# Summing the 16 states of a selective scan: a third adding DMA and four VectorE steps in place of six

## What was changed

A third DMA, issued by GpSimd in slot 15, adds the second half of quad 2 onto its first half. VectorE halves quad 3, adds the half of quad 2 to it, adds the two rows that are left and then xc * D: four steps, all in slot 1 of the next round, behind the x3T subtraction. GpSimd's product with zs goes to slot 1 and VectorE's x1 addition to slot 3. The two older adding DMAs are issued ahead of the product of their slot instead of behind it. GpSimd adds b2 in slot 0 instead of slot 11 (but for the first unit). TensorE does the experts' products ahead of the others in slot 2 of every round. Renamed semaphores, at their definition, are left out below.

```diff
@@ -192,7 +192,7 @@
             sem("ehid_mm"), sem("silu_done"), sem("eout_mm"), sem("ym_done"), sem("acc_done"))
         stored = sem("stored")
         crow_done, crow_stored = sem("crow_done"), sem("crow_stored")
-        quad_added = [sem("quad_added0"), sem("quad_added1")]
+        quad_added = [sem("quad_added0"), sem("quad_added1"), sem("half_added")]
         C_loaded = [sem(f"C_loaded{q}") for q in range(4)]
         crows = nc.dram_tensor("crows", (2, NS, T), FP32, kind="Internal").ap()
 
@@ -270,7 +270,7 @@
                         if b >= 1 and q < 2:
                             sp.wait_ge(quad_added[q], 16 * b)
                         elif b >= 1:
-                            sp.wait_ge(ysum_done, 2 * (b - 1) + q - 1)
+                            sp.wait_ge(fold_done if q == 2 else ysum_done, b)
                         sp.dma_start(hC[:, 4 * q:4 * q + 4, 0:length(b)],
                                      crows[b % 2:b % 2 + 1, 4 * q:4 * q + 4, 0:length(b)].broadcast_to([P, 4, length(b)])).then_inc(C_loaded[q], 16)
                 b = i - 3
@@ -455,7 +455,7 @@
                     b, m = state_at(st, n + 2)
                     if b is not None:
                         broadcast_B(b, m)
-                    if st[SCAN] is None and n == 2:
+                    if n == 2:
                         experts(st, n)
                     for k, (name, slots, stage, *_) in enumerate(turns):
                         for part, slot in enumerate(slots):
@@ -464,7 +464,7 @@
                                 if part == 0:
                                     wait_bank(i, k)
                                 product(st, name, b, part)
-                    if not (st[SCAN] is None and n == 2):
+                    if n != 2:
                         experts(st, n)
 
             rounds(body)
@@ -558,7 +558,7 @@
                     if front is not None and n == 2:
                         act.wait_ge(conv_mm, front + 1)
                         if front >= 2:
-                            act.wait_ge(ysum_done, 2 * front - 3)
+                            act.wait_ge(ysum_done, front - 1)
                             act.wait_ge(u_done, front - 1)
                             act.wait_ge(delta_mm, front - 1)
                             act.wait_ge(bc_mm, front - 1)
@@ -672,31 +672,20 @@
                 dve.wait_ge(B_mm, b * NS + n + 1)
                 nc.vector.tensor_tensor(wide(B_bank(b, n), b), of(u, b), wide(B_bank(b, n), b), ALU.mult).then_inc(dBx_done, 1)
 
-            SUM_AT = 15
-
-            def sum_pairs(b, q):
-                a = 4 * q
-                dve.wait_ge(hC_done, b * NS + 4 * q + 4)
-                if q == 2:
-                    dve.wait_ge(quad_added[1], 16 * (b + 1))
-                nc.vector.tensor_tensor(hC[:, a:a + 2, 0:length(b)], hC[:, a:a + 2, 0:length(b)], hC[:, a + 2:a + 4, 0:length(b)], ALU.add).then_inc(quad_done, 1)
-
-            def sum_quad(b, q):
-                a = 4 * q
-                dve.wait_ge(quad_done, 2 * b + q - 1)
-                nc.vector.tensor_tensor(hC[:, a, 0:length(b)], hC[:, a, 0:length(b)], hC[:, a + 1, 0:length(b)], ALU.add).then_inc(quarter_done, 1)
-
-            def sum_total(b, q):
-                dve.wait_ge(quarter_done, 2 * b + q - 1)
-                if q == 2:
-                    if b >= 1:
-                        dve.wait_ge(out_mm, b)
-                    nc.vector.scalar_tensor_tensor(out=wide(ysum, b), in0=of(xc, b), scalar=vec[:, V_D:V_D + 1],
-                                                   in1=hC[:, 4 * q, 0:length(b)], op0=ALU.mult, op1=ALU.add).then_inc(ysum_done, 1)
-                else:
-                    dve.wait_ge(ysum_done, 2 * b + q - 2)
-                    nc.vector.tensor_tensor(wide(ysum, b), wide(ysum, b), hC[:, 4 * q, 0:length(b)],
-                                            ALU.add).then_inc(ysum_done, 1)
+            def sum_states(b):
+                nt = length(b)
+                dve.wait_ge(hC_done, b * NS + NS)
+                nc.vector.tensor_tensor(hC[:, 12:14, 0:nt], hC[:, 12:14, 0:nt], hC[:, 14:16, 0:nt], ALU.add).then_inc(last_done, 1)
+                dve.wait_ge(last_done, b + 1)
+                dve.wait_ge(quad_added[2], 16 * (b + 1))
+                nc.vector.tensor_tensor(hC[:, 12:14, 0:nt], hC[:, 12:14, 0:nt], hC[:, 8:10, 0:nt], ALU.add).then_inc(fold_done, 1)
+                dve.wait_ge(fold_done, b + 1)
+                nc.vector.tensor_tensor(hC[:, 12, 0:nt], hC[:, 12, 0:nt], hC[:, 13, 0:nt], ALU.add).then_inc(pair_done, 1)
+                dve.wait_ge(pair_done, b + 1)
+                if b >= 1:
+                    dve.wait_ge(out_mm, b)
+                nc.vector.scalar_tensor_tensor(out=wide(ysum, b), in0=of(xc, b), scalar=vec[:, V_D:V_D + 1],
+                                               in1=hC[:, 12, 0:nt], op0=ALU.mult, op1=ALU.add).then_inc(ysum_done, 1)
 
             def router_head(b):
                 dve.wait_ge(router_mm, b + 1)
@@ -762,6 +751,11 @@
                         drive(b, m)
 
                     if middle is not None and n == 3:
+                        dve.wait_ge(out_mm, middle + 1)
+                        if middle >= 1:
+                            dve.wait_ge(xx_done, middle)
+                            dve.wait_ge(norm_done[2], middle)
+                        nc.vector.tensor_tensor(wide(x1, middle), of(xa, middle), wide(pG[BANK["out"]], middle), ALU.add).then_inc(x1_done, 1)
                         dve.wait_ge(x1_done, middle + 1)
                         statistics(2, middle, wide(x1, middle))
                     if norms is not None and n == 4:
@@ -791,22 +785,12 @@
                     for b, e in experts_at(WEIGH_AT, n, st):
                         if e not in ACT_WEIGHS:
                             weigh(b, e)
-                    if n == 0 and middle is not None:
-                        sum_quad(middle, 2)
-                        sum_total(middle, 2)
-                        sum_pairs(middle, 3)
-                        sum_quad(middle, 3)
-                        sum_total(middle, 3)
                     if n == 1 and expert is not None:
                         dve.wait_ge(x3hi_done, expert + 1)
                         nc.vector.tensor_tensor(wide(x3T[1], expert), wide(pG[BANK["t3"]], expert), wide(x3T[0], expert).bitcast(FP32),
                                                 ALU.subtract).then_inc(x3T_done, 1)
-                    if n == 2 and middle is not None:
-                        dve.wait_ge(out_mm, middle + 1)
-                        if middle >= 1:
-                            dve.wait_ge(xx_done, middle)
-                            dve.wait_ge(norm_done[2], middle)
-                        nc.vector.tensor_tensor(wide(x1, middle), of(xa, middle), wide(pG[BANK["out"]], middle), ALU.add).then_inc(x1_done, 1)
+                    if n == 1 and middle is not None:
+                        sum_states(middle)
                     if n == 4:
                         if expert is not None:
                             router_head(expert)
@@ -848,8 +832,6 @@
                         nc.vector.tensor_tensor(xu(middle), xu(middle), wide(pG[BANK["ffn"]], middle), ALU.add).then_inc(res_done, 1)
                         dve.wait_ge(res_done, middle + 1)
                         statistics(3, middle, xu(middle))
-                    if scan is not None and n == SUM_AT:
-                        sum_pairs(scan, 2)
             rounds(body)
 
 
@@ -885,6 +867,17 @@
                 st = stages(i)
                 norms, front, scan, middle = st[NORMS], st[FRONT], st[SCAN], st[MIDDLE]
                 for n in range(NS):
+                    if scan is not None and n in (8, 12):
+                        k = n // 4 - 2
+                        pool.wait_ge(hC_done, scan * NS + n)
+                        if k == 1:
+                            pool.wait_ge(quad_added[0], 16 * (scan + 1))
+                        nc.gpsimd.dma_start(hC[:, n - 4:n, 0:length(scan)], hC[:, n - 8:n - 4, 0:length(scan)],
+                                            accum_op=ALU.add).then_inc(quad_added[k], 16)
+                    if scan is not None and n == 15:
+                        pool.wait_ge(quad_added[1], 16 * (scan + 1))
+                        nc.gpsimd.dma_start(hC[:, 8:10, 0:length(scan)], hC[:, 10:12, 0:length(scan)],
+                                            accum_op=ALU.add).then_inc(quad_added[2], 16)
                     if scan is not None:
                         pool.wait_ge(scan_done, scan * NS + n + 1)
                         if n % 4 == 0:
@@ -893,21 +886,7 @@
                             nc.gpsimd.tensor_copy(carry[:, n:n + 1], hs[:, n % R_H, length(scan) - 1:length(scan)])
                         nc.gpsimd.tensor_tensor(hC[:, n, 0:length(scan)], hs[:, n % R_H, 0:length(scan)], hC[:, n, 0:length(scan)],
                                                 ALU.mult).then_inc(hC_done, 1)
-                        if n in (8, 12):
-
```

(24 more changed lines are left out.)

## The computation

```python
x = L0_attn_x                                            # (8, 512, 128)
x = x + attn(layernorm(x))                               # a Mamba block with its FFN
x = x + moe(layernorm(x))                                # 8 experts, top 2, all computed

# in attn: the selective scan, D_STATE = 16
def step(h, inp):
    dA_t, dBx_t, C_t = inp
    h = h * dA_t + dBx_t
    y = jnp.einsum('bdn,bn->bd', h, C_t)                 # sum over the 16 states
    return (h, y)
_, ys = jax.lax.scan(step, h0, (dA, dBx, Cmat))
y = ys + xc * D_param
y = y * silu(z)
x = x + einsum(y, out_proj_w)
h = relu(layernorm(x) @ w1.T + b1)
x = x + h @ w2.T + b2
```

## The kernel as it stood

| | |
|---|---|
| time, median of 3 runs | 556.86 us (554.97 to 557.25) |
| the profiled execution | 556.06 us, span 554.3 us |
| busy share of the span: PE, DVE, ACT, POOL | 78%, 76%, 74%, 73% |
| chain that ended last | POOL 52%, issue 21%, PE 9%, DVE 8%, DMA 6% |
| issue of one adding DMA on POOL (L902, at 301.96) | 0.79 us |
| adding DMA of 512 KB, issue to landing (median) | 5.1 us |
| adding of b2 on POOL (L917, at 299.46) | 1.27 us |
| a halving of 128x1024 on DVE (L682, at 315.71) | 1.22 us |
| scan 2 of the next unit on DVE (L778) starts | 321.20 us |

### One profiled run, no edit

How to read it: one execution, slowest core, us unless ns; L and a number is a source line. 1 busy time by engine, 2 the same in 40 slices (tenths; PEclk the granted TensorE clock), 3 DMA queues, 4 the chain that set the end, 5 groups by cost and what they waited for, 6 DMA issues and landing times.

```text
span 554.3 us, 7914 instructions
## 1 busy us (share of the span) xinstructions
PE 432.5 (78%) x2465; PEld 335.4 (61%) x2465; DVE 423.7 (76%) x745; ACT 410.3 (74%) x788; POOL 405.4 (73%) x445
## 2 busy tenths in 40 slices
PE   1726445657579988989889988977897998998986
PEld 0414124225356876677757775866676786887876
DVE  2067988987977799797989799979998887855420
ACT  4498862868199867986798859885977878975663
POOL 3354984788487978796898688878987797786433
PEclk9957557689689999998999989999999999999999
DMA  7661167046504560345215530554154134231000
GB/s 210 201 263 44 31 176 247 4 96 162 200 1 89 142 229 2 78 124 189 88 41 143 170 126 8 147 158 165 22 134 135 37 79 115 76 57 22 20 11 11
DMA packets 20411, 58.89 MB, mean 106 GB/s; under 512 B 2033, under 2 KB 13345, under 8 KB 14737
## 3 DMA queue, kind: packets, MB, share of 16 engines
q1 hardware_dynamic: 16240, 41.60, 21.6%
q0 software_dynamic: 4128, 16.78, 15.2%
HBM read 39.24 MB, written 2.36 MB: 75 GB/s over the span
## 4 chain that ended last, share of the span: by engine, by line
POOL 52%; issue 21%; PE 9%; DVE 8%; DMA 6%; ACT 3%; SPq 1%; POOLq 0%; DVEq 0%; ACTq 0%
POOL hC L894 23%; POOL xs L882 11%; DMA hC<-hC 5%; POOL rstd L872 4%; PE pO L440 3%; PE pG L380 2%; DVE hs L778 2%; POOL hC L902 2%; POOL delta L935 2%; PE pH L430 2%; POOL reld L931 2%; POOL xs L909 1%; POOL ysum L906 1%; POOL vare L869 1%; POOL xs L917 1%
## 5 line engine op out<-in xcount | busy, mean ns | idle before, releaser
L894 POOL TENSOR_TENSOR hC<-hs,hC 128x512 f32<-128x512 f32 (+1 forms) x144 | 173.9, 1233 | 51.6 <-DVE hs L778 51.3
L778 DVE TENSOR_TENSOR_SCAN hs<-dA,pBC 128x512 f32<-128x512 f32 (+1 forms) x128 | 146.0, 1141 | 0.2
L440 PEld LDWEIGHTS pO<-m2w,hm 128*128 128x128 f32 x1024 | 122.2, 192 | 13.2 <-issue 12.1
L440 PE MATMUL pO<-m2w,hm 128*128 128x128 f32 x1024 | 127.2, 276 | 2.3 <-ACT ym L519 1.9
L430 PE MATMUL pH<-x3T,m1wp 128*128 128x512 f32 (+1 forms) x432 | 116.5, 407 | 15.8 <-ACT hm L615 15.7
L882 POOL TENSOR_TENSOR xs<-xs,ym 128x512 f32<-128x512 f32 (+1 forms) x72 | 88.5, 1229 | 34.2 <-ACT ym L519 27.0
L673 DVE TENSOR_TENSOR pBC<-u,pBC 128x512 f32<-128x512 f32 (+1 forms) x144 | 89.8, 624 | 15.7 <-PE pBC L412 15.3
L430 PEld LDWEIGHTS pH<-x3T,m1wp 128*128 128x128 f32 x432 | 76.9, 198 | 36.1 <-ACT hm L615 19.5
L412 PE MATMUL pBC<-bc,sel 96*128 96x512 bf16 (+1 forms) x144 | 57.7, 402 | 47.5 <-DVE hs L778 47.4
L499 ACT ACTIVATE dA<-delta,negA 128x512 f32<-128x512 f32 (+1 forms) x144 | 84.8, 663 | 0.1
L615 ACT ACTIVATE hm<-pH 128x512 f32<-128x512 f32 (+1 forms) x144 | 71.9, 548 | 12.4 <-PE pH L430 11.5
(11 more groups left out here) (101 smaller groups left out, 692.2 us busy)
## 6 DMA issues: line engine op xcount, KB each, us to landing
hC<-crows SPq DMA_DIRECT2D x28, 1024.0 KB, 4.7
hC<-hC POOLq DMA_DIRECT2D x14, 1024.0 KB, 6.9
hC<-crows SPq DMA_DIRECT2D x8, 512.0 KB, 3.9
hC<-hC POOLq DMA_DIRECT2D x4, 512.0 KB, 5.1
out<-xs SPq DMA_DIRECT2D x7, 256.0 KB, 5.2
hid<-in_moe_w SPq DMA_DIRECT2D x1, 1024.0 KB, 6.3
m2w<-in_moe_w SPq DMA_DIRECT2D x1, 1024.0 KB, 8.3
ym<-in_conv_rows SPq DMA_DIRECT2D x1, 512.0 KB
```

The costliest lines, as they stand in the source:

```text
L440: last = nc.tensor.matmul(tok(pO, j), hm[:, (e % 2) * FE + f, j * P:(j + 1) * P], m2w[:, e, f, :], start=(f == 0), stop=(f == FE - 1))
L778: nc.vector.tensor_tensor_scan(hs[:, n % R_H, 0:length(scan)], dA[:, n, 0:length(scan)], wide(B_bank(scan, n), scan), carry[:, n:n + 1] if ...
L894: nc.gpsimd.tensor_tensor(hC[:, n, 0:length(scan)], hs[:, n % R_H, 0:length(scan)], hC[:, n, 0:length(scan)], ALU.mult).then_inc(hC_done, 1)
```

## Expected

The prediction took the path around the seam of two rounds to run through VectorE and GpSimd: scan 2 1.9 us later per round, partly absorbed in the body, 0.5 us net over about seven seams, 3.5 us; 560 us, range 547 to 569.

## Timing with the edit

The edit cost 3.3% of the run time.

The changed kernel takes 574.47 us against 557.0 us on the same chip: 1.0327 times the time before, 95% interval 1.0306 to 1.0347. It is slower, by about 17.5 us; the forecast was 560 us, so the side was right and the size about a sixth of the real one. A row of a profile is of one execution of its kernel.

What follows compares the result with a forecast made beforehand.

Steps and rivals of the forecast that it cites:

- VectorE's won time would be lost again before x3T: In slot 1 the sums stand behind the x3T subtraction, which hangs on a GpSimd, transpose and ScalarE chain the change doesn't shorten.
- The seam: Where two rounds meet, 14.29 of a round's 56.79 us; the sums were to end there at 322.4 against 318.38.
- x3T 0.8 us later: In the seam, the third DMA's 0.8 us issue on GpSimd precedes the inversion, so x3T comes at about 317.9, not 317.09.
- the price of the late sums: At the seam, scan 2 on VectorE starts near 323.1 instead of 321.2, 1.9 us later per round; 0.5 us net kept.
- the give-back: In the round's body, b2 leaving slot 11 gives GpSimd 1.27 us, and VectorE's 2.46 us of idle time absorb some.
- about seven seams: Over the whole kernel, 0.5 us net at each of about seven seams, 3.5 us in all.
- The forecast's way to the other side: GpSimd, TensorE and ScalarE start the seam sooner, x3T comes early, VectorE's saved 3.5 us shows every round; about 545 us.

## Afterwards

### Why the prediction had the side right and the size wrong

**The main cause of the 17.5 us** is two parts of the change: the place of the sums of the states in slot 1, behind the x3T subtraction, and the third adding DMA. With them the sums end later, and GpSimd's product with zs, TensorE's out and delta products and then ScalarE wait for them. Counted from the start of scan 15, the sums ended later in each of the nine units, by 1.6 to 5.6 us, 30 us together. With the sums, the product with zs, x1 and TensorE's order back in their old slots and the third DMA gone, they ended 1.0 us sooner together than before the change (from 2.7 us sooner to 1.6 later), and the kernel took 557.48 us (1.0019 times the time before, 1.0002 to 1.0036), though b2 and the earlier DMA issues stayed moved. With only the old slots it took 568.3 us (1.0222), with only the DMA gone 572.83 us (1.0266), with both kept 574.47 us (1.0327), so each part hides some of the other. In slot 1 the sums come after the x3T chain, late enough for the third DMA to have landed: the addition that needs it waited once, 1.6 us. In slot 0 it waited in all nine units, 20.1 us together.

Four things stay open. With only the old slots the sums ended 6.3 us later together, and yet the kernel was 11.3 us slower than before the change; how the 20.1 us of waiting for the third DMA make that up is not shown, and before the change VectorE waited 24.0 us for the second adding DMA. Which of the things that were moved back together (sums, product with zs, x1, TensorE's order) weighs how much was not separated. Neither is what TensorE's clock adds: over the nine us from the product with zs its mean in a seam was 0.81 before the change, 0.62 after it, and 0.62 with both parts undone. And the earlier DMA issues were kept in every run, so their effect is unknown; with both parts undone the four full rounds were 2.9 us longer than before the change (233.4 against 230.5) and the two ends 2.0 us shorter.

**That VectorE's won time would be lost again before x3T** was right. The forecast said that the x3T subtraction hangs on inversion, normalisation, transpose and ScalarE, which the change doesn't shorten. VectorE was rid of 24.0 us of waiting for a DMA and waited 31.9 us for x3T, in place of 4.5.

**The seam was sized nearly right, in part by luck.** Forecast: sums 4.0 us later. Measured from the start of scan 15: 17.58 us in place of 14.23, so 3.35. Two errors cancelled in part. The forecast put x3T 0.8 us later, by the issue of the third DMA ahead of the inversion. The inversion did start 0.74 us later (6.93 us after scan 15, before 6.19), but its first step took 0.19 us in place of 1.06, now that no halving ran beside it, and TensorE began the transposes 0.30 us after their input was ready, before 1.05; so ScalarE's x3T ended 0.88 us sooner (12.06 us after scan 15, before 12.94). And the sums took 4.89 us, not 3.8, because the first step ran beside a GpSimd product and took 2.12 us in place of 1.22. The side was a narrow call too: slower had a chance of 0.40.

**The step that failed is the price of the late sums: scan 2 and the give-back.** The forecast priced a seam by the start of scan 2 on VectorE, 1.9 us later, and let the body give 1.4 us of that back, since the b2 addition left it and VectorE had 2.46 us of idle time there; 0.5 us was left per seam. In the seam that was forecast scan 2 came only 1.05 us later (18.10 us after scan 15 in place of 17.05), but the body of the round, the 42.5 us outside the seam, gave back only 0.38 us (42.50 to 42.12), and the four full rounds grew by 1.3 to 3.0 us each. Idle time of VectorE in the body was no reserve: the chain that ended last runs from the sums over GpSimd's product, the out product and delta on TensorE into ScalarE. None of these had become shorter, and at a granted clock of 0.50 the out product took 2.05 us in place of 1.31. The forecast left that path out.

**Pricing the seams alike failed too.** The forecast took "about seven seams" at one price. The start and the end cost more: 2.0 us up to the first unit's product with zs, 2.1 us in the next round, and 6.2 us (42.4 to 48.6) in the round that leads to the short units, the most of any. Up to the ninth unit's product it is 20.3 us, less 1.8 us in the rest of the span.

**The rivals.** The forecast's way to the other side, x3T coming early, did come in part (0.88 us), but the sums stood behind it. The release of xc in the last sum step did idle ScalarE for 4.6 us in a seam, but with a third buffer for xc the kernel still took 572.83 us: delta stood behind the same out product. Swapping the sums and the x3T subtraction within slot 1 gave 573.61 us: in a full seam the sums ended 1.1 us sooner and the x3T subtraction came 4.3 us later, and in other seams the sums waited for the third DMA, 12.2 us in all. Moving b2 back gave 578.91 us, no gain.

### What to carry to other kernels

Before a wait is taken from an engine that runs in order, look at what its next instruction waits for: if that is another engine's chain that your change doesn't shorten, work that stood in the wait was free, and the same work behind the chain is not. Put a sum whose result several engines want ahead of such a wait, not behind it, and count the rounds at the start and the end of the pipeline by themselves: with the sums in their old slots, the third DMA was waited for 3.2 and 5.4 us in the first two units and 0.5 to 2.6 us in the next three. Price a late result by what waits for it, not by idle time elsewhere. Undo the parts of a change in pairs as well as singly: here each alone gave back about 2 and 6 us, and the two together 17 us.

### What the runs showed of the hardware

A VectorE addition with both inputs in SBUF and a GpSimd step that reads SBUF slow each other, by about 1 us here: a VectorE addition of 128x1024 took 1.22 to 1.23 us alone and 2.18 to 2.32 us beside GpSimd, and the b2 addition on GpSimd 1.27 us alone and 2.26 us beside VectorE. The delay is not always shared: with the old slots and no third DMA, one VectorE addition took 1.22 us while the GpSimd product that started with it took 2.35. A scan, which takes an operand from PSUM, took 1.21 us beside a GpSimd product of 1.30 us. The Trainium skill, page "SBUF — State Buffer", section "Who interferes with whom", states that a VectorE instruction with two SBUF inputs contends with a GpSimd instruction that reads SBUF, and one with at most one such input, outside the 2-port perf modes, does not. The trace agrees, with 2.18 us against 1.23 for the addition and 1.21 us for the scan. So VectorE steps saved or moved are not worth their own durations alone: without the third DMA the five steps took 7.2 us in slot 0 beside GpSimd's work, and 5.1 us in slot 1, where GpSimd stood idle.

The adding DMA of 512 KB took 5.4 us from issue to landing (median of the page after), and 0.88 us of GpSimd to issue; the VectorE step that it replaces takes 1.22 us.
